# A feed-forward moved to the last group, four score banks for short rows, and a reordered opening

## The diff under test

- Rows of steps 0 to 3 are at most 512 columns wide, one bank. Their four scores now get four banks (both halves of both score tensors), and a score waits for the exponentials that used its own bank.
- The feed-forward leaves the opening. Its weights are loaded behind the last group's, split by GpSimd, and gates, low-rank products, transposes and the product with B run in steps 2 to 7 of the last group, two tiles in one round, in split fp32r (three matmuls for a product), all in the projection bank. The result is added to the accumulator tile by tile.
- The first half group's six projections are written to six banks, in the order K, four q, V; K is projected in two halves of tokens, and the last q's first 128 columns are roped ahead of the rest. The six weights are loaded at once into six buffers; ScalarE rounds the high parts, GpSimd takes the low parts; VectorE sums the rope and adds bo. All of x is normalised into four buffers. 24 transposes of the identity are issued behind the second transpose of x.
- The tables that place softmax work within a step (rows, maxima, exponentials and so on) have new entries.

```diff
-V_TURN = 6
+V_TURN = NT
...
+AHEAD = (K_UNIT, Q_UNIT, Q_UNIT + 1, Q_UNIT + 2, Q_UNIT + 3, V_UNIT)
+FFN_TILES = 2
+FFN_ROUNDS = NT // FFN_TILES
+FFN_GROUP = PASSES * PAIR - 1
...
+GATE_AT = {0: (2, 4), 1: (2, 5), 2: (3, 7), 3: (4, 1), 4: (5, 4), 5: (5, 7), 6: (6, 6), 7: (6, 7)}
+SHIFT_AT = {0: (2, 5), 1: (4, 1), 2: (5, 8), 3: (6, 7)}
...
+FFN_AT = {0: (3, 5), 1: (3, 7), 2: (4, 5), 3: (4, 8), 4: (6, 2), 5: (6, 4), 6: (7, 4), 7: (7, 9)}
+ADD_AT = {0: (3, 5), 1: (3, 5), 2: (4, 5), 3: (5, 1), 4: (6, 3), 5: (6, 5), 6: (7, 5), 7: (7, 8)}
...
-def score_base(i):
+def score_base(i, h):
+    if i < NT // 2:
+        return h // 2 * HALF
     return P if i == NT // 2 else 0
+def scores_before(ls, h):
+    if 0 < ls % NT < NT // 2:
+        return h + 1
+    return R - 1 + h % 2 if h < 2 or ls % NT == 0 else R + h - 1
...
+        first_stage = [stage[:, 0], stage[:, 1], probs_odd[:, 2, 0:HID], probs_odd[:, 2, HID:S],
+                       probs_odd[:, 3, 0:HID], probs_odd[:, 3, HID:S]]
...
-        ffn_ps = [score_ps[0][:, HID:S], score_ps[1][:, HID:S], ctx_ps[:, :]]
+        first_ps = [proj_ps[:, :], score_ps[0][:, 0:HID], score_ps[1][:, 0:HID], score_ps[0][:, HID:S],
+                    score_ps[1][:, HID:S], ctx_ps[:, :]]
+        gate_ps = proj_ps[:, 0:FFN_TILES * (ER + E)].rearrange("p (n e) -> p n e", n=FFN_TILES)
...
             load_x(1)
-            load_unit(0, 0)
-            load_unit(0, 1)
+            load_first(0)
+            load_first(1)
+            sp.dma_start(cos_sb[:, 0:HALF], cos_t[:, 0:HALF]).then_inc(cos_loaded, 16)
+            sp.dma_start(sin_sb[:, 0:HALF], sin_t[:, 0:HALF]).then_inc(sin_loaded, 16)
             load_x(2)
+            load_first(2)
             load_x(3)
-            for u in range(2, UNITS):
-                sp.wait_ge(w_split, u - 1)
-                load_unit(0, u)
...
+            sp.wait_ge(wo_split, PASSES * PAIR * R)
+            sp.dma_start(aw_stage, aw_v).then_inc(aw_loaded, 16)
+            sp.wait_ge(aw_split, 1)
+            sp.dma_start(bt_stage, b_t).then_inc(bt_loaded, 16)
...
+            def split_aw():
+                pool.wait_ge(projected, job_index(PASSES - 1, PAIR - 1, 1, V_UNIT) + 1)
+                pool.wait_ge(aw_loaded, 16)
+                pool.tensor_copy(aw_hi, aw_stage).then_inc(aw_hi_done, 1)
+                pool.wait_ge(aw_hi_done, 1)
+                pool.tensor_tensor(aw_lo, aw_stage, aw_hi.bitcast(F32), ALU.subtract).then_inc(aw_split, 1)
...
-            clear(probs_odd, 2)
+            pool.wait_ge(xn_done, 2)
+            split_first(0)
+            pool.wait_ge(xn_done, 4)
+            split_first(1)
+            split_first(2)
+            split_first(3)
+            split_first(4)
+            first_lo(K_UNIT)
+            split_first(5)
+            first_lo(Q_UNIT)
+            first_lo(Q_UNIT + 1)
+            first_lo(Q_UNIT + 2)
+            first_lo(Q_UNIT + 3)
+            split_wo(0, 0, 2)
+            split_wo(0, 0, 3)
...
+            def first_unit_hi(n):
+                act.wait_ge(first_loaded[n], 16)
+                act.activation(w_hi[:, AHEAD[n]], first_stage[n].rearrange("p (k d) -> p k d", k=KT), ACT.Copy)\
+                    .then_inc(w_hi_done, 1)
+            def first_hi(unit):
+                n = rope_index(0, 0, 0, unit)
+                act.wait_ge(rope_summed, n + 1)
+                skip = R if unit == Q_UNIT + R - 1 else 0
+                act.activation(split_dst(0, 0, unit)[0][:, skip:], in_row_tiles(straight[:, n % 2])[:, skip:],
+                               ACT.Copy).then_inc(rope_hi, 1)
...
+            take_std(0)
+            take_std(1)
             take_x(0)
+            first_unit_hi(0)
+            first_unit_hi(1)
             take_x(1)
             take_x(2)
             take_x(3)
             take_std(2)
+            take_job(0, 0, 0, K_UNIT)
+            take_job(0, 0, 0, Q_UNIT)
             act.wait_ge(biases_set, 1)
             take_x(4)
+            first_hi(K_UNIT)
+            take_x(5)
+            take_std(3)
+            take_job(0, 0, 0, Q_UNIT + 1)
+            first_hi(Q_UNIT)
+            take_x(6)
+            take_job(0, 0, 0, Q_UNIT + 2)
+            first_hi(Q_UNIT + 1)
+            take_x(7)
+            first_hi(Q_UNIT + 2)
+            last_q_early()
+            last_q_rest()
             take_job(0, 0, 0, V_UNIT)
+            first_v_hi()
             exp_head(0, 0, 0)
+            take_job(0, *ended_job(0, "B"))
             exp_head(0, 0, 1)
+            exp_head(0, 0, 2)
+            first_hi(Q_UNIT + 3)
             normalise(0, 0, 0)
+            exp_head(0, 0, 3)
...
+                n = rope_index(0, 0, 0, unit)
+                dve.wait_ge(sin_done, n + 1)
+                dve.wait_ge(cos_done, n + 1)
+                dve.tensor_tensor(straight[:, b], straight[:, b], rot[:, b], ALU.add).then_inc(rope_summed, 1)
...
+            def last_q_early():
+                unit = Q_UNIT + R - 1
+                n = rope_index(0, 0, 0, unit)
+                dve.wait_ge(roped, n - 1)
+                last_q_parts(slice(0, P), (early_swapped, early_cos, early_sin), 2)
+                dve.wait_ge(early_cos, 1)
+                dve.wait_ge(early_sin, 1)
+                dve.tensor_tensor(straight[:, n % 2, 0:P], straight[:, n % 2, 0:P], rot[:, n % 2, 0:P], ALU.add)\
+                    .then_inc(early_summed, 1)
+                hi, lo = (t[:, 0:R] for t in split_dst(0, 0, unit))
+                summed = in_row_tiles(straight[:, n % 2])[:, 0:R]
+                dve.wait_ge(early_summed, 1)
+                dve.tensor_copy(hi, summed).then_inc(early_hi, 1)
+                dve.wait_ge(early_hi, 1)
+                dve.tensor_tensor(lo, summed, hi.bitcast(F32), ALU.subtract).then_inc(early_roped, 1)
...
+            def gates_shift(r):
+                step = 8 * r
+                dve.wait_ge(gated_in, FFN_TILES * (r + 1))
+                dve.wait_ge(br_loaded, 16)
+                dve.tensor_tensor(logits[:], gate_ps[:, :, ER:ER + E],
...
+            def add_ffn(n):
+                dve.wait_ge(ffn_out, n + 1)
+                if ADD_AT[n] >= (n, n + 3):
+                    dve.wait_ge(acc_added, FFN_GROUP * NT + n + 1)
+                else:
+                    dve.wait_ge(acc_added, (FFN_GROUP - 1) * NT + n + 1)
...
+            stats_of(0)
+            invert_std(0)
+            normal_x(0)
+            stats_of(1)
+            normal_x(1)
+            invert_std(1)
+            normal_x(2)
+            normal_x(3)
+            x_lo(0)
+            x_lo(1)
+            x_lo(2)
+            x_lo(3)
+            stats_of(2)
+            invert_std(2)
+            normal_x(4)
+            normal_x(5)
+            first_rope(K_UNIT)
+            stats_of(3)
+            x_lo(4)
+            invert_std(3)
+            normal_x(6)
+            normal_x(7)
+            x_lo(5)
+            first_rope(Q_UNIT)
+            first_rope(Q_UNIT + 1)
+            first_rope(Q_UNIT + 2)
+            add_bo(0)
+            last_q_early()
+            x_lo(6)
+            last_q_rest()
+            dve.wait_ge(consts_done, CONSTS)
+            row_max(0, 0, 0)
+            x_lo(7)
+            first_rows(0)
+            add_bo(1)
+            add_bo(2)
+            add_bo(3)
+            invert(0, 0, 0)
+            add_bo(4)
+            add_bo(5)
+            row_max(0, 0, 1)
+            row_max(0, 0, 2)
+            first_rows(1)
+            invert(0, 0, 1)
+            row_max(0, 0, 3)
+            invert(0, 0, 2)
+            invert(0, 0, 3)
+            add_bo(6)
+            add_bo(7)
+            first_v_lo()
...
                     if is_ahead(it, gl, c):
-                        if unit == V_UNIT + 2:
-                            pe.wait_ge(v_taken, 1)
-                        elif unit >= 2:
-                            pe.wait_ge(cos_done, max(1, unit - 2))
+                        before = AHEAD.index(unit)
+                        pe.wait_ge(w_split, before + 1)
...
-                if not (isinstance(n, int) and n < 2):
-                    pe.wait_ge(exps, n - 1)
-                if i % (NT // 2) == 0 and h == 0:
+                if it or ls:
...
+            def first_half(half):
+                pe.wait_ge(w_split, 1)
+                pe.wait_ge(turn_lo, 2 * (half + 1))
+                cols = slice(half * 2 * P, (half + 1) * 2 * P)
+                o = first_ps[0][:, cols]
+                for k in range(KT):
+                    pe.matmul(o, w_hi[:, K_UNIT, k, :], xT_hi[:, k, cols], start=(k == 0), stop=False)
+                    pe.matmul(o, w_hi[:, K_UNIT, k, :], xT_lo[:, k, cols], start=False, stop=False)
+                    last = pe.matmul(o, w_lo[:, K_UNIT, k, :], xT_hi[:, k, cols], start=False, stop=(k == KT - 1))
+                if half == 1:
+                    last.then_inc(projected, 1)
...
+            def gate_in(n):
+                b = n % FFN_TILES
+                if n == 0:
+                    pe.wait_ge(aw_split, 1)
```

(227 more changed lines are left out.)

344 lines of the change are left out of this document (127 added, 217 removed).

## The computation

```python
xn = layernorm(x)                                  # x: 1024 tokens x 512, fp32
q, k, v = xn @ Wq + bq, xn @ Wk + bk, xn @ Wv + bv  # 32 query heads, 8 key and value heads of 128
q, k = rope(q), rope(k)
scores = q @ k.T / sqrt(128), causal; probs = softmax(scores)
attn = (probs @ v) @ Wo + bo
gates = 8 * softmax(xn @ Wr.T + br)                # 8 experts
low = xn @ A.T                                     # 8 experts of rank 16
ffn = 2 * einsum("bshr,hor,bsh->bso", low, B, gates)
out = x + attn + ffn
```

## Where the time went without the edit

| | before |
|---|---|
| median of 3 runs | 1047.9 us (1046.72 to 1049.17) |
| profiled execution, its own time | 1046.36 us |
| its span | 1044.6 us |
| TensorE matmul busy | 1004.9 us (96%) |
| VectorE busy | 607.0 us (58%) |
| ScalarE busy | 708.2 us (68%) |
| GpSimd busy | 606.5 us (58%) |
| DMA moved | 28.00 MB |
| chain that ended last: TensorE | 87% of the span |

### Profiler output for the unedited kernel

How to read it: one execution, slowest core, us unless ns; L and a number is a source line. 1 busy time by engine, 2 the same in 40 slices (tenths; PEclk the granted TensorE clock), 3 DMA queues, 4 the chain that set the end, 5 groups by cost and what they waited for, 6 DMA issues and landing times.

```text
span 1044.6 us, 14764 instructions
## 1 busy us (share of the span) xinstructions
PE 1004.9 (96%) x5272; PEld 841.7 (81%) x5272; DVE 607.0 (58%) x1334; ACT 708.2 (68%) x1375; POOL 606.5 (58%) x532
## 2 busy tenths in 40 slices
PE   6789999999999999999999999999999999999997
PEld 5668888788888888878888888888888888887875
DVE  7855656465654566455554665645565556645664
ACT  3447777676766767676775777767676677767764
POOL 3879743695537936488346865369454883647000
PEclk9899999999999999999999999999999999999999
DMA  5110100011000110001000010001100110000000
GB/s 193 41 41 21 51 11 1 21 41 31 11 1 23 39 30 11 17 24 52 1 11 21 22 51 11 1 21 41 31 11 2 33 39 21 11 1 21 21 21 21
DMA packets 33658, 28.00 MB, mean 27 GB/s; under 512 B 1840, under 2 KB 26928, under 8 KB 33584
## 3 DMA queue, kind: packets, MB, share of 16 engines
q1 hardware_dynamic: 32336, 25.43, 8.3%
q10 hardware_dynamic: 1248, 1.62, 0.4%
HBM read 24.95 MB, written 2.10 MB: 26 GB/s over the span
## 4 chain that ended last, share of the span: by engine, by line
PE 87%; DVE 5%; ACT 4%; POOL 2%; issue 2%; DMA 1%; ACTq 0%; POOLq 0%; DVEq 0%
PE turn L1178 11%; PE proj L1036 7%; PE proj L1038 7%; PE proj L1037 7%; PE ctx L1210 7%; PE ctx L1214 6%; PE ctx L1212 6%; PE ctx L1008 6%; PE score L1065 6%; PE score L1064 6%; PE score L1063 6%; PE ctx L1010 5%; PE ctx L1009 5%; DVE ctx_lo L751 1%; ACT ctx_hi L726 1%
## 5 line engine op out<-in xcount | busy, mean ns | idle before, releaser
L751 DVE TENSOR_TENSOR pT_lo<-turn,pT_hi 128x512 fp32r<-128x512 f32 x288 | 194.7, 686 | 153.1 <-ACT pT_hi L711 152.8
L711 ACT ACTIVATE pT_hi<-turn 128x512 fp32r<-128x512 f32 x288 | 165.6, 596 | 98.0 <-PE turn L1178 96.2
L773 DVE TENSOR_REDUCE neg_max<-score 128x1 f32<-128x32 f32 (+31 forms) x256 | 181.2, 708 | 8.7
L477 POOL TENSOR_TENSOR straight<-straight,cos_sb 128x512 f32<-128x512 f32 x38 | 49.3, 1298 | 214.7 <-ACT rot L605 214.7
L1036 PE MATMUL proj<-xT_hi,w_hi 128*128 128x512 f32 x372 | 149.1, 401 | 3.8 <-DVE xT_lo L751 1.9
L1038 PE MATMUL proj<-xT_hi,w_lo 128*128 128x512 f32 x372 | 145.6, 392 | 0.0
L1037 PE MATMUL proj<-xT_lo,w_hi 128*128 128x512 f32 x372 | 145.3, 391 | 0.0
L1063 PE MATMUL score<-kT_hi,qT_hi 128*128 128x512 f32 (+15 forms) x384 | 129.0, 336 | 6.9 <-ACT probs_odd L612 6.9
L1210 PE MATMUL ctx<-pT_hi,v_hi 128*128 128x512 f32 x288 | 130.2, 452 | 3.1 <-DVE pT_lo L751 3.0
L1065 PE MATMUL score<-kT_hi,qT_lo 128*128 128x512 f32 (+15 forms) x384 | 128.0, 333 | 0.0
L1064 PE MATMUL score<-kT_lo,qT_hi 128*128 128x512 f32 (+15 forms) x384 | 127.7, 332 | 0.0
(11 more groups left out here) (104 smaller groups left out, 2004.6 us busy)
## 6 DMA issues: line engine op xcount, KB each, us to landing
stage<-wq SPq DMA_DIRECT2D x32, 256.0 KB, 2.8
stage<-wo SPq DMA_DIRECT2D x32, 256.0 KB, 2.6
acc<-x SPq DMA_DIRECT2D x4, 512.0 KB, 6.2
stage<-wk SPq DMA_DIRECT2D x8, 256.0 KB, 2.8
stage<-wv SPq DMA_DIRECT2D x8, 256.0 KB, 2.9
out<-acc SPq DMA_DIRECT2D x8, 256.0 KB, 2.0
cos_sb<-cos_t ACTq DMA_DIRECT2D x1, 512.0 KB, 5.4
sin_sb<-sin_t ACTq DMA_DIRECT2D x1, 512.0 KB, 6.2
```

Of the source, the lines that this page charges most:

```text
L751: return dve.tensor_tensor(out_lo, src_ps, hi.bitcast(F32), ALU.subtract)
L773: dve.tensor_reduce(neg_max[:, h:h + 1], o, AX.X, ALU.max, negate=True).then_inc(max_done, 1)
```

## A guess before measuring

Latencies were taken to bound the kernel ahead of step 0, TensorE's queue of matmuls behind the first steps. 1047.9 - 18 + 13 - 6 = 1036.9 us; likeliest 1037, eight times in ten within 1028 to 1046.

## Measured

Run time went down by 0.98%.

| | before | after |
|---|---|---|
| median | 1047.66 us (4 runs, 1046.72 to 1049.17) | 1037.95 us (4 runs, 1036.99 to 1038.71) |
| ratio | 1 | 0.9902, 95% interval 0.9886 to 0.9919 |
| span of the profiled execution | 1044.6 us | 1036.9 us |

The change made the kernel 9.7 us faster by medians; the two profiled executions differ by 7.7 us.

The account below looks back on a forecast made before the run.

Parts of the forecast that it names:

- The three terms: Whole kernel: opening 18 us less, last group 13 us more, four score banks 6 us less.
- The opening: Ahead of step 0: without gate chain and feed-forward matmuls, step 0 comes at about 49 us, 18 us less.
- The low clock: Opening, 40 to 50 us, granted clock 0.79: 3 of the 18 us saved are the low clock.
- The banks: Scores: four banks end the 0.86 us stop in step 1; of 11.5 us of such stops, 6 us gained.
- The last group: Feed-forward matmuls return where TensorE is full: 17 us, some 4 in idle time, cost 13 us.
- The strongest case for slower: Step 0 at 60 us, last group 17 us plus 3 of waits, banks gain 1: 1060 us; slower 0.07.

## Review

### Why the prediction was right in its total and wrong in its terms

The main cause of the measured gain is the third and fourth bank for the short scores. With nothing but these banks added in groups 1 to 7, the kernel before took 1038.87 us (ratio 0.9929, 0.9907 to 0.9951); with all of the change but these banks in groups 1 to 7 it took 1050.56 us (ratio 1.0022, 1.0008 to 1.0036). The faster opening and the work moved into the last group cancel: by the starts of VectorE's additions that end the steps, 11.6 us were won by the end of group 0 against 13.3 us given back in group 7.

- **Total and direction.** 1037 us was forecast, with 1028 to 1046; 1037.95 us was measured. The three terms summed to 11 us; 9.7 us came by medians, 7.7 us between the profiled executions. That the total came out so near is partly luck: the opening brought 6.4 us less than forecast, the banks and tables 3.4 us more.
- **The opening, forecast at 18 us with step 0 at 49 us: this step failed.** Step 0's first transposes moved from 67.04 to 56.25 us, and 11.6 us were left by the end of group 0. The forecast added up the durations in VectorE's list of operations. What the trace shows is a loop through ScalarE, VectorE and GpSimd with two rope buffers: ScalarE swaps the halves of a q, VectorE sums the rope, ScalarE rounds the high part, GpSimd takes the low part, and ScalarE may swap the next q only when GpSimd has taken the low part of the job two before it. So the swaps of the second and third q start only at 27.16 and 33.19 us, when GpSimd is done. The fourth starts at 38.55 us, behind the rounding of the third, for which ScalarE had waited 1.40 us for VectorE's sum, and V is taken at 40.98 us. ScalarE's timeline of the new kernel, with its idle time before each:

```profile
27.16 1.39 ACT L692 ACTIVATE rot<-score,bias_now 64x512 f32<-64x512 f32 x2 [0.88 <-POOL kT_lo L595]
...
33.19 1.39 ACT L692 ACTIVATE rot<-score,bias_now 64x512 f32<-64x512 f32 x2 [1.35 <-POOL qT_lo L595]
...
37.89 0.63 ACT L763 ACTIVATE qT_hi<-straight 128x512 fp32r<-128x512 f32 x1 [1.40 <-DVE straight L987]
38.55 0.75 ACT L700 ACTIVATE rot<-score,bias_now 64x128 f32<-64x128 f32 x2
```

  And some of what was won was lost again in group 0. Its third addition came 13.65 us sooner than before, its fourth 11.75 us: between them, up to 92.70 us, TensorE waited 1.68 us for the low part of a q from GpSimd, where the old opening left no such wait.
- **The low clock, forecast as 3 us saved: wrong sign.** TensorE finished the projections early, stood idle for 5.88 us, and the granted clock of 40 to 50 us was then 0.52, against 0.79 before (50 to 60 us: 1.00, against 0.87). The kernel before had a like stop, of 5.24 us, with some 4 us of TensorE's work at the low level behind it (from 48.82 us); the new kernel has some 8 us of it (from 41.74 to 49.5 us). So the low clock did not go, it grew. With 50 transposes of the identity issued in that stop the clock stayed at 1.00 and the kernel took 1035.97 us, 2.0 us less. The Trainium skill, TensorE: Matmul & The Clock Gate, section "What's actually happening", puts it as "the default state is throttled, and activity releases the throttle"; by that rule, the trace agrees: the stop comes first, 0.42 us between wide matmuls after it.
- **The 24 transposes of the identity, not priced at all.** They run from 11.37 to 16.0 us on TensorE ahead of the third transpose of x. With them left out the kernel took 1036.71 us, 1.2 us less, although K's projection then runs at half pace for some 3.5 us. The full pace came at about the same time either way, at 16.7 us without them and by 17.0 us with them.
- **The banks, forecast at 6 us: mechanism right, size too small.** The forecast took about half of 11.5 us of stops in front of scores. That row counts each stop twice, for the weight load and for the matmul; the matmuls themselves waited 5.2 us, six times, between 140 and 900 us. So the 6 us were, by luck, the whole of seven stops of 0.86 us, and more than that came: the new kernel gained 1.3 to 1.5 us a group, 9.4 us by the start of group 7. The banks alone give 1.1 us a group, 7.5 us; 0.86 us of it is the stop, and the matmul behind a stop is not overlapped, which adds 0.1 us (0.23 us to the next start instead of 0.12). The rest of the 9.4 us goes with the new tables: the wait of 0.38 us for pT_lo, six times from 140 to 900 us in the kernel before and in the one with the banks alone, is not in the new one. The tables need the banks: with two banks they cost 0.3 us a group against the old tables. That a short row fits its own bank rests on the width: rows of steps 0 to 3 are at most 512 columns. The Trainium skill, PSUM — Partial Sum Buffer, section "The four PSUM rules", gives 512 fp32 columns to a bank; this case's widest tile written by one matmul has 512.
- **The last group, forecast at 13 us: right as a sum, by another split.** 13.3 us were measured behind step 0 of that group. The forecast was 17 us of matmuls less 4 us of idle time. With the feed-forward left out the new kernel took 1028.8 us, so its work costs 9.2 us by medians and 9.5 us of the 13.3, not 13. The other 3.8 us are there without it: behind step 0 the new order of work takes that much longer than the old one, a cost that the forecast put at nothing. That the sum came out at 13 is luck. The matmuls' pace was forecast rightly: the gate's narrow ones start 0.11 us apart, as here in the new kernel:

```profile
961.50 0.28 PE L1326 MATMUL proj<-w_hi,xT_hi 128*128 128x136 f32 x1
961.61 0.28 PE L1327 MATMUL proj<-w_lo,xT_hi 128*128 128x136 f32 x1
961.72 0.28 PE L1328 MATMUL proj<-w_hi,xT_lo 128*128 128x136 f32 x1
```

- **The strongest case for slower**, 1060 us, had step 0 at 60 us, 20 us in the last group, and banks that only move waits (1 us won). None of the three happened (56.25 us, 13.3 us, and 7.5 us for the banks alone). The last one decided: without the four banks in groups 1 to 7 the rest of the change is 2.7 us slower than before by medians.

What stays open: which of the new tables' entries bring the last 0.3 us a group, where the 3.8 us of the last group's new order arise, and what the opening would take with both remedies, the filled stop and no 24 transposes; that was not tried.

### What to carry to other kernels

Look first for short stops that repeat in every group: a stop of 0.86 us, seven times, with two half-empty buffers beside it, was worth more than the whole new opening net of what it displaced. Count such a stop once: a row that mixes weight loads and matmuls holds it twice. Work moved out of a stage of latencies into one where TensorE is nearly full has a price there (17 us of matmuls cost 9.5 us, and the changed order 3.8 us more: 13.3 us paid for 11.6 us won), so both ends belong in one sum. Price a stage of latencies by following one job through all engines and its ring of buffers, not by adding up the busiest engine, and look for the stop in which TensorE's clock will fall. Filling such a stop won 2.0 us here; the like transposes ahead of ready work cost 1.2 us.

### What the runs showed of the hardware

- Behind a stop of 5.88 us the pace was halved for some 8 us, from 41.74 us: wide matmuls started 0.42 to 0.43 us apart until 49.5 us, then 0.23 us. With the stop filled by 50 transposes the granted clock of 30 to 50 us was 1.00, and the wide matmuls behind it started 0.23 us apart.
- At the very start the granted clock of a window reads 1.00 while the pace is the slow one. In the kernel without the 24 transposes, 10 to 20 us is given with clock 1.00, and K's matmuls of 256 columns start 0.21 us apart up to 16.7 us and 0.12 us apart from there. Starts of like matmuls tell the clock there better than its column:

```profile
10.00:20.00 10.00, 9.31 (x47) 8.43 (x46) 8.29 (x15) 4.19 (x8) 8.37 (x8) 1.00 1.09 348
```
